# Routing of a mixture-of-experts layer split anew between VectorE and GpSimd, inside a fused decoder layer

**Profile.** One profiled execution on the slowest core, in us unless ns is written; L12 is line 12 of the kernel. 1 busy time (PEld: TensorE's weight loads), 2 busy tenths in 40 slices (PEclk: granted clock), 3 DMA queues, 4 the chain that ended last, 5 costly groups with the idle time before them and its releaser, 6 DMA issues. The chain is left out here.

```text
span 543.9 us, 10287 instructions
## 1 busy us (share of the span) xinstructions
PE 520.0 (96%) x3384; PEld 465.0 (85%) x3384; DVE 370.4 (68%) x983; ACT 303.7 (56%) x737; POOL 328.6 (60%) x361
## 2 busy tenths in 40 slices
PE   7999999999999999999879999999899999999994
PEld 5899999999999998898768988787788888888883
DVE  2578778888788778877987446778844554445465
ACT  5877768777766766776554763673323333422223
POOL 3876768677777797566553464787325655633224
PEclk9999999999999999999998999999999999999998
DMA  7641022123211211211110233243052333211202
GB/s 199 185 163 58 30 79 69 48 70 98 92 53 53 69 60 38 70 57 42 51 39 11 77 102 108 72 143 115 5 146 88 117 119 102 91 59 58 64 16 77
DMA packets 26292, 43.45 MB, mean 80 GB/s; under 512 B 3904, under 2 KB 10176, under 8 KB 26240
## 3 DMA queue, kind: packets, MB, share of 16 engines
q1 hardware_dynamic: 26240, 42.79, 25.3%
HBM read 41.60 MB, written 1.18 MB: 79 GB/s over the span
## 5 line engine op out<-in xcount | busy, mean ns | idle before, releaser
L589 POOL TENSOR_TENSOR silu_c<-silu_g,cw 128x512 f32<-128x512 f32 x48 | 63.2, 1317 | 94.1 <-ACT silu_g L760 59.7
L498 POOL TENSOR_SCALAR probs_n<-probs,inv_sum,zero 128x128 f32<-128x128 f32 (+1 forms) x128 | 63.3, 504 | 89.0 <-DVE inv_sum L837 88.8
L805 DVE TENSOR_TENSOR h_lo<-h_sb,h_hi 128x512 fp32r<-128x512 f32 x48 | 62.0, 1291 | 76.8 <-ACT h_hi L767 76.7
L646 ACT ACTIVATE probs<-s_neg,row_min 128x128 f32<-128x128 f32 (+1 forms) x128 | 57.3, 448 | 90.5 <-DVE row_min L831 87.5
L482 POOL TENSOR_TENSOR wf_lo<-wf_raw,wf_hi 128x768 fp32r<-128x768 f32 x24 | 48.9, 2037 | 3.3 <-ACT wf_hi L668 3.3
L805 DVE TENSOR_TENSOR qk_lo<-bank_f,qk_hi 128x512 fp32r<-128x512 f32 x64 | 44.1, 690 | 8.1 <-ACT qk_hi L615 8.1
L760 ACT ACTIVATE silu_g<-bank_s 128x512 f32<-128x512 f32 x24 | 14.4, 599 | 57.5 <-PE bank_s L1092 57.5
L482 POOL TENSOR_TENSOR v_lo<-v_raw,v_hi 128x512 fp32r<-128x512 f32 x32 | 41.3, 1291 | 3.8 <-ACT v_hi L627 3.8
L760 ACT ACTIVATE silu_g<-bank_f 128x512 f32<-128x512 f32 x24 | 14.3, 598 | 51.1 <-PE bank_f L1092 51.0
L1090 PE MATMUL bank_a<-wo_hi,z_hi 128*128 128x256 f32 x128 | 38.8, 303 | 3.7 <-DVE z_lo L805 3.4
L1090 PE MATMUL bank_f<-wv_hi,xt_hi 128*128 128x256 f32 x128 | 37.6, 294 | 1.5 <-DVE qk_lo L805 1.4
(11 more groups left out here) (238 smaller groups left out, 1892.0 us busy)
## 6 DMA issues: line engine op xcount, KB each, us to landing
wf_raw<-w_ffn SPq DMA_DIRECT2D x24, 384.0 KB, 3.9
cw<-combine_dram SPq DMA_DIRECT2D x32, 192.0 KB, 2.8
raw_a<-w_qk SPq DMA_DIRECT2D x16, 256.0 KB, 2.7
raw_b<-w_qk SPq DMA_DIRECT2D x16, 256.0 KB, 2.6
raw_v<-w_v SPq DMA_DIRECT2D x16, 256.0 KB, 2.7
raw_o<-w_o SPq DMA_DIRECT2D x32, 128.0 KB, 2.2
cw<-combine_dram SPq DMA_DIRECT2D x32, 128.0 KB, 2.9
cw<-combine_dram SPq DMA_DIRECT2D x32, 64.0 KB, 2.6
```

The costliest lines, as they stand in the source:

```text
L498: pool.tensor_scalar(dst[:, part], probs[:, part], inv_sum[:, j:j + 1], zero[:, 0:1], ALU.mult, ALU.add).then_inc(norm_done, 1)
L589: pool.tensor_tensor(silu_c[n % 2][:], silu_g[n % 2][:], cw[n % CW_BUFS][:], ALU.mult).then_inc(silu_c_done, 1)
L646: act.activation(probs[:, part], s_neg[:, part], ACT.Exp, bias=row_min[:, j:j + 1], scale=-1.0, accum_out=row_sum[:, j:j + 1]).then_inc(ex ...
L805: return dve.tensor_tensor(dst, src, hi.bitcast(F32), ALU.subtract)
```

**Old kernel.**

- time, median of 3 runs: 547.63 us (545.71 to 548.37)
- the profiled execution: 545.68 us, span 543.9 us
- mean granted clock of TensorE: 0.992
- TensorE busy: 520.0 us, 96%
- VectorE busy: 370.4 us, 68%
- ScalarE busy: 303.7 us, 56%
- GpSimd busy: 328.6 us, 60%
- DMA: 43.45 MB, mean 80 GB/s

**Computes.**

```python
x = layernorm(x + attention(x))          # 16 heads of 128, causal
x = layernorm(x + adjacency(ctx, x))     # top 76 of 256 similarities per row, sigmoid, symmetrised, mixed with x
x = layernorm(x + moe(x))                # 32 experts, d_ff 96

# moe
router_logits = x @ gate_weight.T
router_probs = softmax(router_logits)
router_top_value, router_indices = top_k(router_probs, 8)
routing_weights = router_top_value / clip(sum(router_top_value), 1e-12)
prim, sec = router_indices[:, :4], router_indices[:, 4:]
sim_cand = sim[sec[:, :, None], prim[:, None, :]]        # sim has 1 on its diagonal
best_sim, best_i = max(sim_cand, -1), argmax(sim_cand, -1)
new_sec = where(best_sim < 0.5, sec, prim[best_i])
combine = sum(one_hot(concat([prim, new_sec])) * routing_weights[..., None], axis=1)
y = sum over experts of (silu(x @ w_gate) * (x @ w_up)) @ w_down * combine[:, expert]
```

**Patch.**

- Logits: one set of matmuls per token tile gives them by token at once (x stationary, the high and low gate side by side); the two parts are added by VectorE. Before, they came out by expert and were transposed.
- Routing: the cast of the indices and the shifts by the largest logit, the weights, the four products that take the best primary (with the three subtractions between them), the products with the one-hots and the last sum go from VectorE to GpSimd; two of the steps that normalise the weights are merged.
- The combine weights of all four tiles of a half are turned in one transpose and stored in four transfers; for half 0 VectorE copies them out of a spare quarter of a PSUM bank, in slot 61.
- First norms of half 0: GpSimd takes one tile at a time, and ScalarE the two tiles of sequence 1; which engine takes which tiles of the second norm is swapped.
- Top-k steps are spread anew over slots 35 to 56.
- Head: the first weight piece is loaded and split in two parts, context loads come earlier, one filler matmul less. The last output-weight piece is split after the second FFN product.

```diff
-TOPK_OF_SLOT.update({n: 2 + n % 2 if n > 35 else 1 for n in range(35, 55)})
+TOPK_OF_SLOT.update({n: 2 if n < 47 or n == 50 else 3 for n in range(36, 57)})
+TOPK_OF_SLOT.update({35: 0, 36: 3, 42: 1, 43: 1, 45: 1, 46: 1})
...
-    (45, "end"): [("turned_lo", 0)], (46, "mid"): [("turned_lo", 1)], (50, "end"): [("top", 0)], (51, "end"): [("choose", 0), ("secondary", 0)],
-    (52, "end"): [("sums", 0)], (53, "end"): [("weights", 0)], (54, "end"): [("best", 0)], (55, "end"): [("take", 0, 0)],
-    (56, "end"): [("take", 0, 1)], (57, "end"): [("sum", 0), ("symmetric", 3)]}
...
+    (46, "mid"): [("turned_lo", 0)], (49, "end"): [("turned_lo", 1)], (50, "mid"): [("logits", 0)],
+    (50, "end"): [("top", 0)], (51, "end"): [("choose", 0)], (52, "end"): [("secondary", 0)], (53, "end"): [("sums", 0)], (54, "end"): [("inverse", 0)],
+    (55, "end"): [("best", 0), ("move", 0)], (57, "end"): [("symmetric", 3)], (58, "end"): [("taken", 0)], (59, "end"): [("prim", 0)],
+    (COMBINE_SLOT, "mid"): [("combine", 0)]}
...
-POOL_AFTER = {3: [("inverse", 0, 1)], 4: [("inverse", 1, 1)], 7: [("mask", 1)], 8: [("exp", 1)], 9: [("kept", 1)]}
+              (50, "end"): [("index", 0)], (53, "end"): [("mask", 0), ("exp", 0)], (54, "end"): [("weights", 0)],
+              (56, "end"): [("kept", 0), ("take", 0, 0)], (57, "end"): [("take", 0, 1)], (58, "end"): [("each", 0)], (59, "end"): [("combine", 0)]}
+POOL_AFTER = {3: [("inverse", 0, 1)], 4: [("inverse", 1, 1)], 7: [("index", 1)], 8: [("mask", 1)], 9: [("exp", 1), ("weights", 1)], 10: [("kept", 1), ("take", 1, 0)],
+              11: [("take", 1, 1)], 12: [("each", 1)], 13: [("combine", 1)]}
...
+            def take(c, part):
+                pool.wait_ge(moved_done, c + 1)
+                for i in range(2 * part, 2 * part + 2):
+                    ins = pool.tensor_tensor(taken_of[:, :, i, :], is_best[:, :, i, :], moved[i][:], ALU.mult)
+                    if i < PRIM - 1:
+                        link(ins)
+                        link(pool.tensor_tensor(moved[i + 1][:], moved[i][:], taken_of[:, :, i, :], ALU.subtract))
+                    else:
+                        ins.then_inc(take_done, 1)
+
+            def each_weight(c):
+                pool.wait_ge(taken_done, c + 1)
+                pool.wait_ge(weights_done, c + 1)
+                link(pool.tensor_tensor(prim_w[:], taken[:], route_w[:], ALU.add))
+                w_b = prim_w[:].rearrange("p t (k a) -> p t k a", a=1).to_broadcast([P, HT, PRIM, E])
+                pool.tensor_tensor(prim_each[:], onehot[:], w_b, ALU.mult).then_inc(each_done, 1)
...
-                for d in range(KC):
-                    ins = three(bank[0:E], (gate_hi[:, d, :], gate_lo[:, d, :]), (xt_hi[:, d, part], xt_lo[:, d, part]), d == 0, d == KC - 1)
-                ins.then_inc(logits_t_done, 1)
...
+                for t in range(HT):
+                    tok, both = slice((HT * c + t) * P, (HT * c + t + 1) * P), routed(c)[:, t]
+                    for d in range(KC):
+                        pe.matmul(both.rearrange("p s e -> p (s e)"), xt_hi[:, d, tok], gate_hl[:, d].rearrange("p s e -> p (s e)"),
+                                  start=t == 0 and d == 0, stop=False, skip_group_check=True)
+                        ins = pe.matmul(both[:, 0], xt_lo[:, d, tok], gate_hl[:, d, 0], start=False, stop=t == HT - 1 and d == KC - 1,
+                                        skip_group_check=True)
                 ins.then_inc(logits_done, 1)
...
-            load_piece("a", 0)
+            sp.dma_start(raw_a[:, 0], w_qk[0, :, 0:KC * P]).then_inc(in_first, 16)
             load_xt(0)
+            sp.dma_start(raw_a[:, 1], w_qk[0, :, KC * P:]).then_inc(w_in["a"], 16)
```

More of the change, by code:

```diff
@@ L68 @@
     (30, "mid"): [("adjacency", 0)], (34, "mid"): [("adjacency", 1)], (42, "mid"): [("adjacency", 2)],
[L69 to L72, removed]
+    (46, "mid"): [("turn", 0)], (49, "end"): [("turn", 1)], (50, "mid"): [("route", 0)],
+    (53, "end"): [("onehot", 0)], (54, "mid"): [("cand", 0)], (57, "end"): [("adjacency", 3)]}
+COMBINE_SLOT = 61
+PE_BLOCK = {(6, "gate"): [("turn", 2)], (6, "up"): [("turn", 3)], (7, "gate"): [("route", 1)],
+            (9, "up"): [("onehot", 1)], (10, "gate"): [("cand", 1)], (15, "gate"): [("combine", 1)]}
 F_JOBS = [("fill", f) for f in HEAD_FILLS]
@@ L93 @@
[L93 to L97, removed]
+    (40, "mid"): [("norm", 0, 1)], (48, "mid"): [("norm", 1, 1)],
+    (46, "mid"): [("turned_hi", 0)], (49, "end"): [("turned_hi", 1)], (50, "mid"): [("logits", 0)],
@@ L99 @@
+    (52, "mid"): [("exp", 0)], (53, "end"): [("onehot", 0)], (54, "mid"): [("cand", 0)]}
+ACT_BEFORE = {4: [("norm", 0, 2), ("norm", 0, 3)], 5: [("norm", 1, 3)]}
+ACT_AFTER = {5: [("turned_hi", 2), ("turned_hi", 3)], 7: [("logits", 1)], 8: [("exp", 1)],
+             9: [("onehot", 1)], 10: [("cand", 1)], 15: [("combine", 1)]}
 DVE_EXTRA = {
-    (0, "mid"): [("proj_lo", 0)], (1, "end"): [("proj_lo", 1)], (5, "end"): [("proj_lo", 2)], (9, "end"): [("proj_lo", 3)],
+    (1, "early"): [("proj_lo", 0)], (2, "early"): [("proj_lo", 1)], (3, "end"): [("gamma",)], (5, "end"): [("proj_lo", 2)], (9, "end"): [("proj_lo", 3)],
@@ L108 @@
-    (52, "end"): [("sums", 0)], (53, "end"): [("weights", 0)], (54, "end"): [("best", 0)], (55, "end"): [("take", 0, 0)],
-    (56, "end"): [("take", 0, 1)], (57, "end"): [("sum", 0), ("symmetric", 3)]}
-DVE_BEFORE = {4: [("mix", 2), ("mix", 3), ("stats", 1, 2), ("stats", 1, 3), ("moments", 1, 1)]}
-DVE_AMID = {5: [("turned_lo", 2), ("turned_lo", 3)]}
+    (35, "start"): [("add", 0)], (35, "early"): [("add", 1)], (36, "end"): [("stats", 0, 0)], (37, "end"): [("stats", 0, 1), ("moments", 0, 0)],
@@ new lines @@
+    (38, "end"): [("shift", 0, 0)], (40, "end"): [("mix", 0)], (41, "end"): [("mix", 1), ("stats", 1, 0)],
+    (42, "mid"): [("symmetric", 2)], (43, "mid"): [("stats", 1, 1), ("moments", 1, 0)],
+    (44, "mid"): [("shift", 1, 0)], (44, "end"): [("norm", 0)],
+    (46, "mid"): [("turned_lo", 0)], (49, "end"): [("turned_lo", 1)], (50, "mid"): [("logits", 0)],
+    (50, "end"): [("top", 0)], (51, "end"): [("choose", 0)], (52, "end"): [("secondary", 0)], (53, "end"): [("sums", 0)], (54, "end"): [("inverse", 0)],
@@ L112 @@
+    (55, "end"): [("best", 0), ("move", 0)], (57, "end"): [("symmetric", 3)], (58, "end"): [("taken", 0)], (59, "end"): [("prim", 0)],
+    (COMBINE_SLOT, "mid"): [("combine", 0)]}
+DVE_BEFORE = {4: [("mix", 2), ("mix", 3)]}
+DVE_AMID = {4: [("stats", 1, 2), ("stats", 1, 3), ("moments", 1, 1)], 5: [("turned_lo", 2), ("turned_lo", 3)], 12: [("taken", 1)], 13: [("prim", 1)]}
 DVE_AFTER = {2: [("add", 2), ("add", 3), ("stats", 0, 2), ("stats", 0, 3), ("moments", 0, 1)], 3: [("shift", 0, 1)],
-             4: [("shift", 1, 1), ("norm", 1)], 7: [("top", 1), ("choose", 1), ("secondary", 1)],
@@ L114 @@
-             8: [("sums", 1), ("weights", 1)], 9: [("best", 1)], 10: [("take", 1, 0)], 11: [("take", 1, 1)], 12: [("sum", 1)],
+             4: [("shift", 1, 1), ("norm", 1)], 7: [("logits", 1), ("top", 1)], 8: [("choose", 1), ("secondary", 1)], 9: [("sums", 1), ("inverse", 1)], 10: [("best", 1), ("move", 1)],
              45: [("last_stats", 0)], 46: [("last_stats", 1)], 47: [("last_inverse", 0), ("last_inverse", 1)]}
 POOL_EXTRA = {(6, "end"): [("scale", 0)], (9, "end"): [("scale", 1)], (13, "end"): [("scale", 2)], (15, "end"): [("scale", 3)],
-              (37, "end"): [("inverse", 0, 0)], (42, "end"): [("inverse", 1, 0)], (38, "end"): [("norm", 0)], (39, "end"): [("norm", 1)], (52, "end"): [("mask", 0), ("exp", 0)], (55, "end"): [("kept", 0)]}
@@ L155, in program @@
         gate_raw = sb("gate_raw", [P, KC, E])
-        gate_hi, gate_lo = pair("gate", [P, KC, E])
+        gate_hl = sb("gate_hl", [P, KC, 2, E], F32R)
         blockdiag = sb("blockdiag", [P, P])
-        logits_t = sb("logits_t", [E, BLK])
-        logits = sb("logits", [P, HT, E])
+        logits, logits_lo = sb("logits", [P, HT, E]), sb("logits_lo", [P, HT, E])
         shifted = sb("shifted", [P, HT, E])
@@ L305, in pieces_of_slot @@
             found = {0: [("b", pair_n + 1)], 1: [("o", pair_n)], 2: [("v", pair_n + 1)], 3: [("a", pair_n + 2), ("p", pair_n)]}[k]
-            return [f for f in found if f[1] < NP]
+            return [f for f in found if f[1] < NP and f != LAST_PIECE]
         def fill_views(f):
@@ L324, in freed_by @@
                 return (v_raw_done, 2 * pair_n + int(what[1]) + 1) if what[0] == "v" else (qk_lo_done, qk_count(i))
-            return {"proj": ctx_proj_lo, "sims": sims_out, "adjacency": symmetric_done, "turn": x2t_lo_done, "route": logits_t_out,
-                    "logits": logits_out, "onehot": onehot_out, "cand": cand_out, "combine": combine_out}[name], i + 1
+            return {"proj": ctx_proj_lo, "sims": sims_out, "adjacency": symmetric_done, "turn": x2t_lo_done, "route": logits_out,
+                    "onehot": onehot_out, "cand": cand_out, "combine": combine_out}[name], i + 1
         def bank_of(job):
```

(130 more changed lines are left out.)

117 lines of the change are left out of this document (50 added, 67 removed).

**Predicted.** It took TensorE to bound the kernel, 520.0 of 543.9 us busy, with VectorE in the way. Gains of 4.5 (gap), 1 (clock), 1 (FFN), 0.7 (head) and 0.5 us (TensorE work), 7.7 off 547.6, gave 540 us, between 536 and 545.5.

**After the run.** Change in run time: -3.0%.

The changed kernel takes 530.52 us (median, 530.43 to 530.57) against 547.51 us for the kernel before in the same comparison: a ratio of 0.9695, with an interval of 0.9675 to 0.9714, 17.0 us faster. The profiled execution before took 545.68 us, 1.8 less than its median, so the two traces show 15.1 us of the 17.0: spans of 543.9 and 528.8 us.

The account below looks back on a forecast made before the run.

Parts of the forecast that it names:

- the engine in the way: VectorE, whose in-order queue also feeds the attention items; the change was to take 5.5 us per half off it.
- what VectorE's steps cost: Per half, four products of 746 ns and three subtractions of 838 ns leave VectorE, 5.5 us; GpSimd takes the same work.
- two slots overfull: Slots 50 and 55 were to stay overfull on VectorE, so not all of the gap was counted.
- the 6.8 us gap: TensorE's idle time while half 0 is routed, given as slots 46 to 56; two thirds, 4.5 us, was to be gained.
- the clock loss: Behind one gap TensorE's granted clock reads 0.59 over 4 us, about 1.6 us lost; 1 us was to be gained.
- The FFN term: TensorE idles 2.6 us under the first FFN blocks while half 1 is routed; 1 us of it was to be gained.
- The way to a slower end: FFN blocks 7 to 12: GpSimd overfull, TensorE waits 5 to 6 us more, about 551 us; chance of slower 0.08.
- Top-k steps move out of the crowded slots: Further relief for VectorE in the slots where half 0 is routed; no size of its own given.
- The head: TensorE idles 2.3 us in its first 8 us; the halved first load was to gain 0.7 us.
- TensorE's work: Shorter logits matmuls and three fewer combine transposes replace wide ones: 0.5 us less work on TensorE.

**Why the prediction missed.**

The prediction was 540 us, between 536 and 545.5; measured were 530.5 against 547.5. The direction and the engine in the way were right, the size was less than half of it.

**The main cause.** VectorE's small routing steps stood behind GpSimd's two-input weight splits, and VectorE is one queue that also feeds the attention items, so TensorE starved. With only those splits cut to 8 columns in slots 50 to 57, and all routing left on VectorE, the kernel before took 539.6 us instead of 547.0, and a cast of 32 columns 0.17 us instead of 1.20. The change takes most of these steps off VectorE; on GpSimd they queue with the splits. With the products, their subtractions, the weight sum and the one-hot product put back on VectorE, the changed kernel took 538.5 us instead of 530.5. Under the FFN, where half 1 is routed, no run cuts the splits; there the cause is read from the rows: four of these steps took 5.6 us beside GpSimd's operations, where 1.2 us would do alone, just ahead of the gap of 2.59 us.

**The step that failed: what VectorE's steps cost, and with it the share of the gaps that was counted.** The prediction took 746 and 838 ns for a product and a subtraction of 128 columns as work that GpSimd would have to take over, and kept two slots overfull. They were 0.29 us of work and the rest waiting. Because it saw load, it credited two thirds of the 6.8 us gap and 1 us of the clock loss, 5.5 us in all; slots 51 to 58, where half 0 is routed, gave 8.0. The gap shrank from 6.8 to 1.7 us, the clock loss of 1.6 us went whole, and the other 1.3 us are not isolated; 0.8 of them lie in slot 58, which the combine transposes left. One of the two slots that it called overfull, 55, did leave a gap of 1.7 us, a wait for z_lo: just ahead of it VectorE spent 1.12 us on a maximum, which is work, and 1.26 us on a comparison beside a split, 0.68 us alone. The other left none that shows.

**The term that was missing.** It looked at 250 to 300 us. Slots 41 to 50, most of which lie ahead of that, gave another 2.0 us, 1.9 of them in slots 41 to 44. In the kernel before GpSimd normalised two tiles in a row for 2.89 us from 200.93 us on, and TensorE then waited 0.42 us for the probabilities; in the changed kernel each norm on GpSimd is one tile (1.40 and 1.22 us) and that wait is gone. The new top-k table alone left these slots as they were. No run isolates the new order of the norms.

**The FFN term.** It credited 1 of 2.6 us, for fear that GpSimd would be overfull; blocks 7 to 13, where half 1 is routed, gave 3.05, and 2.6 of these lie in block 12, where the gap was. The prediction estimated 0.33 us for a product of 128 columns on GpSimd; it took 0.46 alone, and GpSimd was busy 16.3 of the 18 us from 360 to 378 us. TensorE was still busy all 18:

```profile
360.00:366.00 6.00, 6.00 (x38) 5.29 (x37) 3.46 (x6) 1.85 (x3) 4.85 (x6) 1.00 0.39 110
366.00:372.00 6.00, 6.00 (x33) 5.14 (x32) 1.58 (x2) 2.45 (x4) 5.61 (x8) 1.00 0.14 44
372.00:378.00 6.00, 6.00 (x38) 4.97 (x37) 2.61 (x4) 1.12 (x2) 5.84 (x7) 1.00 0.00 0
```

These are windows of the changed kernel: TensorE, its weight loads, VectorE, ScalarE, GpSimd. In the program the down product of a block stands two blocks later; that this lead took up GpSimd's lateness is argued, not tested. The way to a slower end that the prediction named, 551 us through GpSimd, did not come about.

**The top-k table.** "Top-k steps move out of the crowded slots" was a misreading: slots 42 to 46 get 6 instead of 12, and slots 51 to 56, where the gaps were, 18 instead of 10. Alone in the kernel before, the table changed nothing (547.0 us both).

**The head.** 0.7 us were forecast and 0.9 gained, but not where the prediction looked. The 2.3 us of idle time that it read in the first 8 us are one wait for GpSimd's mask, and that is 2.3 us in the changed kernel too. The gain lies in slots 0 to 4, 19.8 us against 21.3; part of it is that TensorE no longer waits for the context (0.62 us before). Against that the first score came 0.6 us later in this trace (14.14 against 13.54 us), but that start varies with one and the same head: the run that put the routing steps back into their old slots had it at 13.42 us. So the number came close by luck.

**TensorE's work.** 0.5 us were forecast for shorter logits matmuls and fewer combine transposes. The new logits show little: slots 45 to 50 of half 0, where they lie, took 29.85 us against 29.96. Slot 58, which the combine transposes left, took 4.57 us against 5.41 without its gap, and slot 61, which got one, 0.10 us more. No run isolates this.

**The sum.** Of the 9.3 us by which the forecast fell short, 2.0 lie in slots 51 to 58 (with its 0.5 us of TensorE work counted there), 2.0 in the FFN blocks under the routing of half 1, 2.0 in slots 41 to 50, 1.9 between the traces (15.1 us) and the medians (17.0), and the rest in small pieces.

**What stays open.** Of the 17.0 us, 0.8 lie in FFN blocks whose instructions are the same (4.24 against 4.22 us each), which no run explains, and 1.8 are the difference between the profiled execution before and its median. The clock may account for most of the 1.8. In the profiled execution before it fell after the gaps of 1.38 and 1.93 us in slot 56, and stayed full after the gap of 2.59 us in block 12. With the new top-k table alone it was the other way round: it stayed full after the same two gaps in slot 56, fell to 0.57 over 383.5 to 387.5 us after a gap of 2.58 us, and block 12 took 8.62 us instead of 7.09. An execution in which it fell at both places is estimated from these two traces at 1.5 us above the profiled one; no trace shows one.

**What to carry to other kernels.**

A duration in a profile can be work plus waiting inside the instruction: compare one step with others of its shape, and if a step of 4 columns takes as long as one of 512, look at what GpSimd ran just then, before pricing it as load. Where VectorE and GpSimd are both busy on SBUF operands, putting dependent small steps onto GpSimd, where they queue behind its big ones, can cost less than letting VectorE, which feeds everything, stand behind them. When a part of a change looks like the clever one (here the new tables), run it by itself: the new top-k table alone and the old slots for the routing steps each left the time as it was.

**What was not expected of the hardware.**

- The length of the step does not matter for the wait: a cast of 128x32 and a product of 128x128 both took 1.2 to 1.3 us behind a split of 1.28 to 1.30 us. In the steady FFN blocks of the changed kernel the same happens to h_lo, 1.42 us each where it starts 0.42 us into GpSimd's silu product, and 0.69 us where it does not overlap one; there it costs nothing, as TensorE never waits for it.
- GpSimd's one-input instructions did not hold VectorE up. In the timeline above a product on VectorE took 0.29 us while GpSimd was normalising probabilities, and in the kernel before h_lo took 0.69 us at 534.07 us inside GpSimd's last norm. The Trainium skill, page "SBUF — State Buffer", section "Who interferes with whom", counts every GpSimd instruction that reads SBUF; here only its two-input ones did it, and the measurement decides.
- GpSimd was 1.6 times as slow as VectorE alone on a product of 128 columns (0.46 against 0.29 us), 1.5 times on the one-hot product of 512, whose second operand repeats 16 values (1.05 against 0.69 us), and 1.9 times on a plain operation of 512 columns (1.30 us for the silu product, 0.69 for h_lo on VectorE). The Trainium skill, page "GPSIMD Engine Reference", section "4.1 Engine selection", gives about 2 times for two inputs and prefers VectorE; the plain operation agrees, and still it was worth 7.9 us to have the products and the steps around them on GpSimd, as they no longer stood in VectorE's queue.
- After gaps of 1.38 and 1.93 us in slot 56, the granted clock before fell to its lower level, 1.2 GHz: 0.59 over 286 to 290 us means the half clock for 0.82 of 4 us, 3.3 us, and half of that, 1.6 us, is lost work. In the changed kernel it stayed at 1.00 throughout 250 to 300 us. A gap does not cost clock in every execution: with the new top-k table alone the same two gaps passed at 1.00 (284 to 292 us), and a gap of 2.58 us in block 12 brought the fall, where the kernel before had passed one of 2.59 us at 1.00 (378 to 386 us).
